# Opening of an attention and FFN kernel: order of query weights, token tiles, projections and copies

### What does this kernel compute?

```python
# x: (4, 4096, 1024); 16 heads of 64; one key and one value head shared by all
r = layernorm(x)
q = einsum('bnd,hkd->bnhk', r, query_proj)
k = einsum('bmd,dk->bmk', r, key_proj)
v = einsum('bmd,dv->bmv', r, value_proj)
attn = softmax(einsum('bnhk,bmk->bnhm', q, k) / sqrt(64))
o = einsum('bnhm,bmv->bnhv', attn, v)
x = x + einsum('bnhv,dhv->bnd', o, output_proj)
r = layernorm(x)
s = einsum('btd,dm->btm', r, Win) + bin_
g = einsum('btmh,mh->btm', relu(s[..., None] * W1 + b1), W2) + b2
out = x + einsum('btm,md->btd', g, Wout) + bout
```

### What was edited?

The weights of pair 1 are loaded behind the second rstd, and the value weights and those of the other pairs one step of the list later or spread over more steps. Token tiles 4 to 7 each wait for the landing of the tile just ahead (before: of the tile two ahead), tiles 8 to 11 each for a pair's query weights as well. The opening does queries ahead of keys and the last keys inside the loop; the value projection goes behind the queries of pair 1. The copies of the queries of pairs 1 to 3 and of slab 1's keys out of PSUM go from VectorE to ScalarE, each ahead of the first exponent of segments 1 to 4. Two of the four key copies of slab 0 go from ScalarE to VectorE. The first segment's products with the values are all put into its last step. The plan's estimates of loads follow, and it may fill TensorE with side work while it waits ahead of products in the first 40 steps.

```diff
     n = len(CHUNKS[s])
+    if s == 0:
+        return list(range(8)) if r == 3 else []
...
-    o = [("V", 0, 0)] + q(0, 1, 2) + tr[:2] + q(0, 3) + tr[2:] + q(0, 4) + [("V", 1, 0)] + q(0, 5, 6, 7)
+    o = q(0, 1) + [("V", 0, 0)] + q(0, 2) + tr[:2] + q(0, 3) + tr[2:] + [("V", 1, 0)] + q(0, 4, 5, 6, 7)
...
+EVAC_BY_ACT = [("Q", 0, 1), ("Q", 0, 2), ("Q", 0, 3), ("K", 1, 0)]
...
-LOADS = {("x", 4): 1650, ("x", 5): 1900, ("x", 6): 2150, ("x", 7): 2400, ("x", 8): 2900, ("x", 9): 3100,
-         ("x", 10): 3300, ("x", 11): 3500}
-LOADS.update({("wq", c): 2000 + 250 * c for c in range(1, NHP)})
+LOADS = {("x", 4): 1850, ("x", 5): 2250, ("x", 6): 2650, ("x", 7): 3050, ("x", 8): 3400, ("x", 9): 3700,
+         ("x", 10): 4000, ("x", 11): 4300}
+LOADS.update({("wq", c): 1750 + 400 * (c - 1) for c in range(1, NHP)})
...
-            force(want + [("exv", j + 1) for j in off[:1]], "v")
+            want += [("exv", j + 1) for j in off[:1]]
+            while g < FILLED:
+                need, free = need_of("pe"), ready_at(want)
+                t = None if need is None else ready_at(need)
+                if t is None or t > clock["pe"] or free is not None and clock["pe"] + PIECE + SWITCH > free:
+                    break
+                run_pe("v")
+                play_dve(clock["pe"])
+            force(want, "v")
...
-                yield [("x", li)], 62
+                yield [("x", li), ("smd", USE_NO["K", 1, 0] + 1 if li >= 8 else 0)], 62
...
+            first_transposes(0)
+            first_transposes(1)
+            first_queries(0)
+            first_keys(0)
+            first_queries(1)
+            first_keys(1)
+            first_transposes(2)
+            first_transposes(3)
+            first_queries(2)
+            first_queries(3)
+            first_keys(2)
             for g in range(-2, NG):
...
+                if g == -1:
+                    first_keys(3)
...
             ln_norm(v, 0)
+            ln_norm(v, 1)
             ln_stats(v, 2)
-            ln_norm(v, 1)
             ln_stats(v, 3)
...
+            for i in (2, 3):
+                v.wait_ge(kmm, i + 1)
+                v.tensor_scalar(k2t[:, i * 128:(i + 1) * 128], kbank[i % 2], SCORE_SCALE, None,
+                                op0=ALU.mult).then_inc(kvv, 1)
...
             for g in range(NG):
+                if g in SEG_AT[1:1 + len(EVAC_BY_ACT)]:
+                    kind, a, b = EVAC_BY_ACT[SEG_AT.index(g) - 1]
+                    n = USE_NO[kind, a, b]
+                    bank = side[bank_of(n)]
+                    sc.wait_ge(smd, n + 1)
+                    if kind == "Q":
+                        sc.activation(qt[:, a, b, :], bank, AF.Copy).then_inc(sva, 1)
+                    else:
+                        sc.activation(k2t[:, a * 512:(a + 1) * 512], bank, AF.Copy, scale=SCORE_SCALE).then_inc(sva, 1)
                 sc.wait_ge(smm, g + 1)
                 sc.activation(ptu[:, g % NPT, :], sps[g % 2][:], AF.Exp,
                               scale=0.125 / SCORE_SCALE).then_inc(ex, 1)
...
-                if i == 2:
+                if i == 3:
                     e.dma_start(wvb[:], wv_d.rearrange("p (j m) -> p j m", m=64)).then_inc(wvl, 16)
-                for c in {2: [1], 3: [2, 3], 4: [4], 5: [5], 6: [6], 7: [7]}.get(i, []):
+                for c in {1: [1], 3: [2], 4: [3], 5: [4], 6: [5], 7: [6, 7]}.get(i, []):
                     e.dma_start(wqb[:, c], wq_d[c].rearrange("p (j m) -> p j m", m=128)).then_inc(wql[c], 16)
...
             for i in range(4, 8):
-                wait_x(e, i - 2)
+                wait_x(e, i - 1)
                 e.dma_start(xt(i), xtile(i)).then_inc(xtl[i - 4], 16)
             for i in range(8, NTILES):
+                if i < 12:
+                    e.wait_ge(wql[i - 5], 16)
                 e.wait_ge(nrm, i - 7 if i < 12 else i - 3)
```

More of the change, by code:

```diff
@@ L172, with evac_no @@
 USE_NO = {u: n for n, u in enumerate(USES)}
+EVAC_BY_ACT = [("Q", 0, 1), ("Q", 0, 2), ("Q", 0, 3), ("K", 1, 0)]
+def evac_no(n):
+    return n + 1 - sum(u in EVAC_BY_ACT for u in USES[:min(n + 1, 32)])
 def bank_of(n):
@@ L250 @@
 MARGIN = 4
+FILLED = 40
+EVAC_ACT = 80
 SEEN_PE = 25
@@ L258 @@
 URGENT = 20
-AT_FIRST = {"pe": 2100, "dve": 2200}
-LOADS = {("x", 4): 1650, ("x", 5): 1900, ("x", 6): 2150, ("x", 7): 2400, ("x", 8): 2900, ("x", 9): 3100,
-         ("x", 10): 3300, ("x", 11): 3500}
-LOADS.update({("wq", c): 2000 + 250 * c for c in range(1, NHP)})
+AT_FIRST = {"pe": 2000, "dve": 2030}
+LOADS = {("x", 4): 1850, ("x", 5): 2250, ("x", 6): 2650, ("x", 7): 3050, ("x", 8): 3400, ("x", 9): 3700,
+         ("x", 10): 4000, ("x", 11): 4300}
+LOADS.update({("wq", c): 1750 + 400 * (c - 1) for c in range(1, NHP)})
 def pace(pe_side, dve_sides):
@@ L285, in note @@
             t += SEEN_PE
+            if name == "smd" and USES[value - 1] in EVAC_BY_ACT:
+                g = SEG_AT[EVAC_BY_ACT.index(USES[value - 1]) + 1]
+                at["sev", value] = max(t, exp_at.get(g - 1, 0) + EXPED) + EVAC_ACT
         elif name in ("opd", "s2d", "ezd"):
@@ L413, in pace @@
             want = wanted(g + 2)
-            if g == -2:
-                want.append(("sev", USE_NO["V", 0, 0] + 1))
             force(want, "s")
@@ L610, in build_nc @@
         sev = sem("side_evac")
+        sva = sem("side_evac_act")
         oev = sem("o_evac")
@@ L643, in build_nc @@
         kmm = sem("first_k_mm")
-        kev = sem("first_k_evac")
+        kev = sem("first_k_evac_act")
+        kvv = sem("first_k_evac_dve")
         qmm = sem("first_q_mm")
@@ L667, in wait_ev @@
         def wait_ev(e, n):
-            if n >= 0:
-                e.wait_ge(sev, n + 1)
+            if n >= 0 and USES[n] in EVAC_BY_ACT:
+                e.wait_ge(sva, EVAC_BY_ACT.index(USES[n]) + 1)
+            elif n >= 0:
+                e.wait_ge(sev, evac_no(n))
         kbank = [sps[1][:, 512:640], obk[:, 0:128]]
@@ L753, in pe_side @@
                         if hh == 0:
-                            r.wait_op(sev, before(n) + 1, GE)
+                            r.wait_op(sev, evac_no(before(n)), GE)
                 elif kind == "ot":
@@ L873, in evac_side @@
                 kind, a, b = USES[n]
+                if USES[n] in EVAC_BY_ACT:
+                    continue
                 bank = side[bank_of(n)]
@@ L925, in evac_side @@
                     v.tensor_tensor(xh, xh, boutbc[:, b * 512:(b + 1) * 512],
-                                    op=ALU.add).wait_op(sev, n + 1, GE).then_inc(bad, 1)
+                                    op=ALU.add).wait_op(sev, evac_no(n), GE).then_inc(bad, 1)
                 note("sev", n + 1)
@@ L952, in norm_side @@
                 yield [("opd", a + 1)], 62
-                v.wait_ge(sev, USE_NO["op", a, 1] + 1)
+                v.wait_ge(sev, evac_no(USE_NO["op", a, 1]))
                 ln_stats_a(v, li)
@@ L973, in ffn_side @@
                     if p == 0:
-                        v.wait_ge(sev, USE_NO["s2", a, 0] + 1)
+                        v.wait_ge(sev, evac_no(USE_NO["s2", a, 0]))
                     z, hh = hz[p % 2][:, 0:w], hr[p % 2][:, 0:w]
@@ L1002, in poly_side @@
                 v.tensor_scalar(em_i, z_i, 0x7FFFFF, 0x3F800000, op0=ALU.bitwise_and, op1=ALU.bitwise_or
-                                ).wait_op(sev, USE_NO["E", j, 0] + 1, GE).then_inc(pol, 1)
+                                ).wait_op(sev, evac_no(USE_NO["E", j, 0]), GE).then_inc(pol, 1)
                 yield [], 61
@@ L1094, in _, with first_transposes, first_keys @@
             te.wait_ge(idl, 16)
[L1095 to L1107, removed]
+            def first_transposes(i):
+                te.wait_ge(nrm, i + 1)
+                if i >= 2:
+                    te.wait_ge(pta, i - 1)
+                view = side[i % 2][:, :].bitcast(BF16)
+                for j in range(DCH):
+                    r = te.transpose(view[:, j * 128:(j + 1) * 128],
+                                     r1u[:, i, j * 128:(j + 1) * 128], identb[:])
+                r.then_inc(ptr, 1)
+            def first_keys(i):
                 if i < 3:
@@ L1111, in _ @@
                     te.wait_ge(ptv, 1)
[L1112 to L1118, removed]
                 if i == 0:
@@ L1126, in _, with first_queries @@
                 r.then_inc(kmm, 1)
+            def first_queries(i):
+                if i == 0:
+                    te.wait_ge(wql[0], 16)
+                if i < 3:
+                    te.wait_ge(pta, i + 1)
+                else:
+                    te.wait_ge(ptv, 1)
+                for j in range(DCH):
+                    r = te.matmul(qbank[i], wqb[:, 0, j, :], r1t[:, 0, j, i * 128:(i + 1) * 128],
+                                  start=(j == 0), stop=(j == DCH - 1))
+                if i >= 2:
+                    r.then_inc(qmm, 1)
+            first_transposes(0)
[9 more added lines that the diff above has]
+            first_keys(2)
             for g in range(-2, NG):
@@ L1137, in _ @@
```

(28 more changed lines are left out.)

### What does the profiler show before the change?

How to read it: one execution, slowest core, us unless ns; L and a number is a source line. 1 busy time by engine, 2 the same in 40 slices (tenths; PEclk the granted TensorE clock), 3 DMA queues, 4 the chain that set the end, 5 groups by cost and what they waited for, 6 DMA issues and landing times.

```text
span 947.2 us, 27069 instructions; the slowest of 8 cores (942.2 to 947.2 us)
## 1 busy us (share of the span) xinstructions
PE 858.3 (91%) x11292; PEld 442.0 (47%) x11292; DVE 749.3 (79%) x982; ACT 896.0 (95%) x981; POOL 78.7 (8%) x151
## 2 busy tenths in 40 slices
PE   3899898999789999998999999998999999899885
PEld 3455445444444444444444444544444444444442
DVE  4778996965179889789996888888997787987735
ACT  3699999999999999999999999999999999999982
POOL 3313241000000000000010000000010000010000
PEclk9999999999999999999999999999999999999996
DMA  8899997001001110001050001001040010051011
GB/s 188 181 195 208 188 210 141 2 12 19 12 7 19 18 18 19 7 2 52 7 140 8 18 18 25 7 8 51 7 141 7 19 24 19 7 173 30 18 46 45
DMA packets 71624, 54.87 MB, mean 58 GB/s; under 512 B 60496, under 2 KB 60624, under 8 KB 71504
## 3 DMA queue, kind: packets, MB, share of 16 engines
q1 hardware_dynamic: 63696, 34.01, 17.1%
q0 software_dynamic: 7520, 18.62, 8.5%
q10 hardware_dynamic: 288, 0.52, 0.1%
HBM read 35.70 MB, written 8.39 MB: 47 GB/s over the span
## 4 chain that ended last, share of the span: by engine, by line
ACT 73%; issue 15%; PE 4%; DMA 4%; DVE 3%; POOL 0%; DVEq 0%; SPq 0%; POOLq 0%; ACTq 0%
ACT ptu L1284 72%; DMA xbuf<-x_own 2%; DMA r1t<-r1u 1%; DMA wqb<-wq 1%; PE ob L810 1%; PE spa L1144 1%; PE sd L720 1%; PE sd L742 1%; PE spb L1144 1%; DVE lnst L833 0%; DVE lnst L837 0%; DVE r1u L863 0%; DVE xbuf L925 0%; PE spb L1068 0%; DVE xbuf L849 0%
## 5 line engine op out<-in xcount | busy, mean ns | idle before, releaser
L1284 ACT ACTIVATE ptu<-spa 128x1024 bf16<-128x1024 f32 x481 | 534.0, 1110 | 10.2 <-PE spa L1144 9.9
L1284 ACT ACTIVATE ptu<-spb 128x1024 bf16<-128x1024 f32 x480 | 533.2, 1111 | 3.5 <-PE spb L1144 3.5
L810 PE MATMUL ob<-vab,ptu 128*128 128x65 bf16 x7688 | 380.4, 195 | 0.5 <-ACT ptu L1284 0.3
L810 PEld LDWEIGHTS ob<-vab,ptu 128*128 128x128 bf16 x7688 | 279.0, 97 | 194.0 <-issue 193.8
L1144 PE MATMUL spa<-qt,k2t 64*128 64x512 bf16 x962 | 187.7, 387 | 30.7 <-ACT ptu L1284 28.0
L1144 PE MATMUL spb<-qt,k2t 64*128 64x512 bf16 x960 | 187.3, 387 | 30.6 <-ACT ptu L1284 29.1
L1144 PEld LDWEIGHTS spa<-qt,k2t 64*128 64x128 bf16 x962 | 46.2, 93 | 123.7 <-ACT ptu L1284 110.2
L1144 PEld LDWEIGHTS spb<-qt,k2t 64*128 64x128 bf16 x960 | 46.1, 93 | 123.8 <-ACT ptu L1284 112.8
L742 PE MATMUL sd<-r1t,wqb 128*128 128x512 bf16 x248 | 81.7, 385 | 2.4 <-DMA wqb<-wq 2.4
L774 PE MATMUL sd<-xtra,ot 128*128 128x512 bf16 x224 | 79.3, 380 | 0.0
L1017 DVE SCALAR_TENSOR_TENSOR r1t<-oacc 128x1024 bf16<-128x1024 f32 x54 | 66.1, 1224 | 1.6
(11 more groups left out here) (124 smaller groups left out, 676.9 us busy)
## 6 DMA issues: line engine op xcount, KB each, us to landing
xbuf<-x_own SPq DMA_DIRECT2D x16, 512.0 KB, 6.1
xbuf<-x_oth SPq DMA_DIRECT2D x16, 512.0 KB, 5.5
out<-xbuf POOLq DMA_DIRECT2D x14, 512.0 KB, 3.1
xbuf<-x_own POOLq DMA_DIRECT2D x12, 512.0 KB, 9.5
wqb<-wq POOLq DMA_DIRECT2D x8, 256.0 KB, 9.5
xtra<-x_own SPq DMA_DIRECT2D x4, 512.0 KB, 7.1
xtra<-wp POOLq DMA_DIRECT2D x8, 256.0 KB, 6.4
r1t<-r1u SPq DMA_TRANSPOSE x38, 3.9
```

The costliest lines, as they stand in the source:

```text
L810: r = te.matmul(osum[:, hd, c * 65:(c + 1) * 65], ptu[:, g % NPT, hd * 512 + c * 128:hd * 512 + (c + 1) * 128], vab[:, CHUNKS[s][i], :], s ...
L1284: sc.activation(ptu[:, g % NPT, :], sps[g % 2][:], AF.Exp, scale=0.125 / SCORE_SCALE).then_inc(ex, 1)
```

### How long did it take before?

| | before |
|---|---|
| time, median of 3 runs | 949.73 us (lowest 948.08) |
| profiled execution, time of its slowest core | 948.72 us |
| its span in the trace (core 6) | 947.2 us |
| ScalarE busy | 896.0 us, 95% |
| TensorE busy (matmul) | 858.3 us, 91% |
| VectorE busy | 749.3 us, 79% |
| exponents: 481 + 480 ACTIVATEs of 128x1024 | 1110 and 1111 ns each |
| ScalarE idle before exponents | 10.2 + 3.5 us |
| chain that ended last | ScalarE 73%, "issue" 15%, TensorE 4%, DMA 4% |

### What happened to the run time?

The kernel needs nearly the same time, 0.43% more.

The kernel became slower: 954.27 us against 949.91 us before; the ratio is 1.0043 with a 95% interval of 1.0029 to 1.0057. The forecast was 943.5 us, between 940 and 948.5. The profiled execution took 955.71 us, its slowest core (core 5) has a span of 954.2 us.

What follows compares the result with a forecast made beforehand. ScalarE's unbroken exponents were taken to bound the kernel, so only opening gaps could be won: 10.3 less 5.2 is 5.1 us, plus about 0.5 for the first exponent. From 948.9, 5.6 less is 943.3; said 943.5, between 940 and 948.5.

Steps and rivals of the forecast that it cites:

- Nothing is given back later, since the keys of the late tiles are needed only tens of microseconds on: After the opening: token tiles arrive later, but their keys are needed tens of microseconds on, so no loss was counted.
- Pair 1's weights come earlier and the 2.93 us gap vanishes: Opening: pair 1's query weights, issued some 4 to 5 us earlier, stop holding pair 0's remaining scores; ScalarE's 2.93 us gap vanishes.
- Each boundary costs one copy and the scores behind it, 1.3 us: Four segment boundaries of the opening: ScalarE's copy, about 0.63 us, plus up to 0.68 us for scores; together 5.2 us.
- The opening wins 5.1 us: ScalarE's five gaps before exponents in the opening, 10.3 us together, less 5.2 us for four boundaries, leave 5.1 us won.
- The first exponent comes 0.5 us earlier: Start of the opening: the first exponent comes about 0.5 us earlier, since the value projection goes behind it.
- The strongest way to the other side: Opening: tiles 4 to 7 load one after another, slab 1's keys come no earlier, four copies add 2.5 us: 951.5 us.

### Why was the prediction wrong?

The main cause of the measured time: TensorE waits, in order, for the DMA transposes of token tiles, and ScalarE's scores wait behind it. The plan that orders its work sets the key projections of later slabs right behind the time at which it believes the transposed tiles to be there, 4 us after the normalised tile. In the trace of the changed kernel's slowest core the transpose that holds it longest takes 5.9 us to land, and 7 us pass from the start of the normalisation. The kernel before had just enough slack: 0.7 us of waits between 50 and 200 us, median of the cores. The change reordered the opening and with it the whole later order, and the waits grew to 3.8 us, for keys that no score needed yet (slab 6's are projected at step 113 of the main loop, one exponent a step, and first used at step 160). In the same stretch TensorE's clock fell to its 1.2 GHz level more often: the granted clock from 50 to 200 us was 0.98, median of the cores, against 0.99 to 1.00 before. With the plan told that the transposes land 6 us later, which put the key projections 5 to 9 steps later in the changed kernel, the waits went to 0.0, this clock to 1.00 on all cores and the time from 954.3 to 949.3 us; with the projections 3 steps earlier in the kernel before, the waits went to 8.4 us, the clock to 0.97 and the time to 961.6 us. Both runs let the plan move other side work as well, but the waits stand in the trace at these very projections. The Trainium skill, "TensorE: Matmul & The Clock Gate" (Part 3, the mechanism), says that matmuls start and end strictly in program order; the trace agrees, a 3.19 us gap of scores stands behind one such matmul.

Point by point:

- *Nothing is given back later, since the keys of the late tiles are needed only tens of microseconds on.* This is the step that failed and that turned the sign. The keys were indeed not needed: scores never starved for them. But TensorE waited where the instruction stood, not where its result is used: 4.9 us were lost between exponents 100 and 170. Set right, this step alone would not have saved the forecast: with the waits gone the changed kernel took 949.3 us, still above the 948.5 that bounded the range, for the opening won nothing that can be measured.
- *Pair 1's weights come earlier and the 2.93 us gap vanishes.* Right: 0.29 us after, though the weights are issued 3.6 us earlier and not 4 to 5, and only the slowest core had a gap of that size there.
- *Each boundary costs one copy and the scores behind it, 1.3 us.* Right: 1.23 to 1.26 us on an ordinary core, four times 5.0 us.
- *The opening wins 5.1 us.* Wrong, in two terms that were mis-sized. The gaps were read on the slowest core, where 26.2 us pass from the first exponent to number 16, the first on slab 1's keys; the median of the cores is 23.6 us. And after the change there are waits that the sum did not have: 0.88 us where all products of the first segment hold TensorE at once, 0.76 and 0.52 us where the third and fourth copies wait for their projections, 0.29 us of the first gap. That leaves 22.8 us, 0.8 us less. Exponent 16 starts at 46.0 us, 46.8 before; other runs with the same opening have it at 46.2 to 47.6, so even this win is not clear.
- *The first exponent comes 0.5 us earlier.* Wrong: 23.1 us, 22.8 before (medians). TensorE starts on the first pair's queries at 15.4 us (15.3 before), now behind a wait for their weights (1.5 us on core 6), and from there to the first scores it takes 7.2 us in both, though two projections less stand in between. On core 6 each group of eight matmuls of 128x128 takes about 1.0 us up to 20.9 us, before up to 18.0 us, and 0.6 us behind; with 0.6 us of waits for copies this takes up what was left out.
- *The strongest way to the other side*, tiles 4 to 7 loading so late that slab 1's keys come no earlier, has the right sign and nearly the size (951.5 us) for another reason: tile 7 was normalised at 38 us, 40 before, median of the cores. On two cores it did happen: there tile 7 was normalised at 41.6 and 40.6 us, and ScalarE waited 3.5 and 3.1 us for scores.

What shifted the plan is only partly settled. The line that plans the statistics of tile 8 behind slab 1's keys, alone in the kernel before, costs some 4 us (953.6 us). Taken out of the changed kernel it brings the token stream back by 5 us, but the plan then sets the keys earlier as well and the time only comes down to 953.0 us. That tiles 8 to 11 wait for query weights has no part in it (955.0 us without that wait). Which other lines of the change bring the order so close to the landings was not tried. What these runs show is that the slack between the landing and the key projection decides, whichever line takes it away.

### What carries over to other kernels?

Where a static order is made from estimated times, a change at the start moves everything behind it: look for the places where an engine that works in order meets a transfer, and compare the estimate there with the landing in the trace (4 us planned, 5.9 us measured). If the result is needed late, put the instruction late; 5 to 9 steps later cost nothing here. Size a gap on the median core as well as on the slowest one: the 2.93 us were one core's.

### What did the hardware show that was not expected?

More time was lost than TensorE waited for transposes. In the kernel before with its keys 3 steps earlier, 7.7 us more of waits came with some 12 us more of time, about 1.5 us per us; in the changed kernel it was 3.1 us of waits and 4.4 us of time. The cores of the changed kernel show where part of the rest lies. Core 7 waited longer in all than core 5, but its clock did not fall (waits from 50 to 200 us, then that stretch with the granted clock third from the end):

```profile
PE sd L745 <- DMA r1t<-r1u: 4.3, 4, 1.4
50.00:200.00 150.00, 137.73 (x1937) 73.07 (x1935) 124.92 (x184) 145.60 (x159) 38.41 (x56) 1.00 0.77 149
```

It took 67.4 us from exponent 100 to exponent 170, core 5 (3.5 us of waits, granted clock 0.97) 71.6 us, and the eight cores before 64.6 to 65.3 us. So the length of the waits alone does not set the loss; the low clock is the likely rest, though core 7's waits were also shorter each (longest 1.4 us, 2.1 on core 5), which was not separated. The waits need not be what makes the clock fall: on core 5 it fell 1.5 us ahead of one, and in the kernel before core 1, which never waited for a key transpose from 50 to 200 us, stood at 0.50 from 129.7 to 133.0 us, behind 3.3 us in which TensorE was busy for 2.01. Part of the loss in the kernel with earlier keys may be token tiles that fall behind in turn (tile 31 normalised at 156 us instead of 148); that was not separated.

The transposes of token tiles take a median of 4.0 us over the changed kernel's run and 3.1 to 7.2 us from least to most on its slowest core. While the 5.9 us of tile 27 ran, the DMA share was 0.16 for the first 2.4 us and 0.89 to 1.20 behind; why this one took so long is not shown.
